# TensorE's image program without a loop, and a wave bank evicted ahead of the last x4 eviction

### Which function is being tuned?

```python
x = x + _L0_conv_ref(_gn(x), L0_conv_weights_real, L0_conv_weights_imag)          # 16 x 16 lowest modes, mixed over channels
x = x + _L1_conv_ref(_gn(x), L1_conv_coeff_real, L1_conv_coeff_imag, L1_conv_proj) # 32 x 32 lowest modes
x = x + _L2_conv_ref(_gn(x), L2_conv_W, L2_conv_b)                                 # 3 x 3, zero padding, bias
x = x + _L3_conv_ref(_gn(x), L3_conv_weight)                                       # 5 x 5 by FFT, reflected edges

def _gn(v, G=16, eps=1e-5):
    g = v.reshape(B_, G, C_ // G, H_, W_)
    m = jnp.mean(g, axis=(2, 3, 4), keepdims=True)
    s = jnp.var(g, axis=(2, 3, 4), keepdims=True)
    return ((g - m) / jnp.sqrt(s + eps)).reshape(v.shape)
```

### Which lines change?

TensorE's loop over images 1 to 14 becomes a Python loop, so that its program is written out and its semaphore waits are against constants. ScalarE's `wave_part(b + 2, 0)` now stands ahead of `take_x4(b, MAIN - 1)` at the end of conv5 of image b; `take_x3` keeps its own only for the first image. ScalarE keeps its loop, one iteration shorter, since image B - 2 has no second next image.

```diff
@@ def _(pe):
             image(0, False, True, True)
-            with pe.Fori(1, B - 1) as b:
+            for b in range(1, B - 1):
                 image(b, True, True, True)
             image(B - 1, True, True, False)
             image(B, True, False, False)
@@ def take_x3(b, with_prev, with_next):
-                if with_next:
+                if with_next and not with_prev:
                     wave_part(b + 1, 0)
@@
-            def conv5(b, with_prev, with_next):
+            def conv5(b, with_prev, with_next, with_second):
@@
                         normalise2(b + 1, at2, at2 % 2)
                         at2 += 1
+                    if with_second and s == MAIN - 1:
+                        wave_part(b + 2, 0)
                     take_x4(b, s)
@@
             take_x3(0, False, True)
-            conv5(0, False, True)
-            with act.Fori(1, B - 1) as b:
+            conv5(0, False, True, True)
+            with act.Fori(1, B - 2) as b:
                 take_x3(b, True, True)
-                conv5(b, True, True)
+                conv5(b, True, True, True)
+            take_x3(B - 2, True, True)
+            conv5(B - 2, True, True, False)
             take_x3(B - 1, True, False)
-            conv5(B - 1, True, False)
+            conv5(B - 1, True, False, False)
```

### What did one profiled run look like?

One profiled execution on the slowest core, in us unless ns is written; L12 is line 12 of the kernel. 1 busy time (PEld: TensorE's weight loads), 2 busy tenths in 40 slices (PEclk: granted clock), 3 DMA queues, 4 the chain that ended last, 5 costly groups with the idle time before them and its releaser, 6 DMA issues.

```text
span 4888.4 us, 215250 instructions
## 1 busy us (share of the span) xinstructions
PE 4555.3 (93%) x90444; PEld 3925.5 (80%) x90444; DVE 2894.2 (59%) x4989; ACT 3041.5 (62%) x5078; POOL 532.3 (11%) x840
## 2 busy tenths in 40 slices
PE   7899583799999999999999999999999999999999
PEld 7898561678888888888888888888888888888877
DVE  7877696565656565656565656565555555555631
ACT  7877463456666666666666666666666666666655
POOL 5555240000000000000000000000000000000000
PEclk8888655799999999999999999999999999999999
DMA  9888214132323232323232222323232323131312
GB/s 294 258 259 261 84 43 121 39 86 52 96 51 93 55 91 58 85 64 78 70 76 72 73 75 67 81 63 86 59 90 55 94 50 98 46 102 37 97 24 58
DMA packets 509772, 445.17 MB, mean 91 GB/s; under 512 B 104288, under 2 KB 506336, under 8 KB 508768
## 3 DMA queue, kind: packets, MB, share of 16 engines
q1 hardware_dynamic: 508832, 431.81, 32.6%
HBM read 289.05 MB, written 142.61 MB: 88 GB/s over the span
## 4 chain that ended last, share of the span: by engine, by line
PE 79%; issue 2%; DVE 1%; ACT 1%; SPq 0%; DMA 0%; DVEq 0%; ACTq 0%
PE bank L1171 75%; PE bank L1152 3%; PE bank L1141 1%; DVE x L1571 1%; ACT x L1470 0%; DVE n L1581 0%; DVE wave L1559 0%; ACT wave L1413 0%; SPq L141 0%; SPq L1056 0%; DMA x<-x_in 0%; SPq L132 0%; PE bank L1232 0%; PE bank L1239 0%; DMA spec_parts<-spectrum_dram 0%
## 5 line engine op out<-in xcount | busy, mean ns | idle before, releaser
L1171 PE MATMUL bank<-x,w 64*64 64x512 f16 x40320 | 2562.7, 378 | 1.5 <-ACT x L1456 1.3
L1171 PEld LDWEIGHTS bank<-x,w 64*64 64x64 f16 x40320 | 1807.3, 105 | 284.3 <-issue 25.6
L1470 ACT ACTIVATE x<-bank,const 64x256 f32<-64x256 f32 x1792 | 888.0, 496 | 681.1 <-PE bank L1171 662.7
L1571 DVE TENSOR_TENSOR x<-bank,x 64x256 f32<-64x256 f32 x2048 | 865.4, 423 | 741.4 <-PE bank L1152 707.9
L1171 PE MATMUL bank<-n,w 64*64 64x387 f16 x24768 | 1235.6, 328 | 33.7 <-issue 33.7
L1171 PEld LDWEIGHTS bank<-n,w 64*64 64x64 f16 x24768 | 1011.1, 106 | 169.7 <-issue 45.2
L1152 PE MATMUL bank<-waves_sb,wave 64*64 64x256 f16 x7680 | 1101.4, 268 | 0.0
L1152 PEld LDWEIGHTS bank<-waves_sb,wave 64*64 64x64 f16 x7680 | 802.9, 190 | 27.8 <-issue 0.4
L1595 DVE BATCH_NORM_STATS2 records_early<-x x576 | 312.9, 556 | 499.2 <-ACT x L1444 268.0
L1420 ACT ACTIVATE n<-x,rstd_b 128x512 f16<-128x512 f32 (+1 forms) x512 | 370.8, 724 | 334.3 <-DVE x L1571 334.3
L1366 POOL COPY x<-x (+2 forms) x512 | 93.2, 212 | 3359.5 <-ACT x L1444 3347.2
(11 more groups left out here) (165 smaller groups left out, 3273.0 us busy)
## 6 DMA issues: line engine op xcount, KB each, us to landing
x_chunk<-x_in SPq DMA_DIRECT2D x128, 1024.0 KB, 7.7
x<-x_in SPq DMA_DIRECT2D x1024, 128.0 KB, 2.7
y_out<-x SPq DMA_DIRECT2D x1024, 128.0 KB, 2.2
spec_parts<-spectrum_dram SPq DMA_DIRECT2D x256, 32.0 KB
coeff<-coeff_r_in SPq DMA_DIRECT2D x8, 512.0 KB, 3.8
coeff<-coeff_i_in SPq DMA_DIRECT2D x8, 512.0 KB, 4.6
spectrum_dram<-spec SPq DMA_DIRECT2D x16, 256.0 KB, 3.2
spectrum_dram<-diagonal SPq DMA_DIRECT2D x16, 256.0 KB, 3.4
```

The lines of the kernel that those rows point to most:

```text
L1171: return nc.tensor.matmul(out[halves(j), 0:rows * width], w[halves(r), wh, a, b, halves(j ^ (s & 1))], src[halves(r), row + a:row + a + ro ...
L1470: last = nc.scalar.activation(place[HALF * h:HALF * (h + 1), 2 * (s % 2):2 * (s % 2) + 2, xi:W:2], src[out_of, h], ACT.Identity, bias=cons ...
L1571: last = nc.vector.tensor_tensor(x2[u % 2][HALF * xi:HALF * (xi + 1), h:ROWS:2, :], bank[4 + u % 2][half, :].rearrange("p (j w) -> p j w", ...
```

### How long did it take before?

| | |
|---|---|
| median of 3 runs | 4888.45 us |
| lowest to highest | 4886.78 to 4891.25 us |
| time of the profiled execution | 4890.27 us |
| its span in the profile | 4888.4 us |
| mean granted TensorE clock | 0.938 |
| TensorE busy (matmuls) | 4555.3 us, 93% |
| ScalarE busy | 3041.5 us, 62% |
| VectorE busy | 2894.2 us, 59% |
| mean DMA | 91 GB/s |

### Faster or slower?

Run time went down by 1.8%.

| | before | after |
|---|---|---|
| median | 4889.65 us (4 runs) | 4803.18 us (4 runs) |
| lowest to highest | 4886.78 to 4891.25 us | 4801.47 to 4804.37 us |
| ratio after / before | | 0.9822, 95% interval 0.9811 to 0.9834 |
| span of the profiled execution | 4888.4 us | 4802.3 us |
| mean granted TensorE clock | 0.938 | 0.943 |

The kernel is 1.8% faster. First, from the page of the kernel after: the span and one engine's row, then the clock by slices, then the queue that brings TensorE's instructions (packets, MB, share).

What follows compares the result with a forecast made beforehand. TensorE was taken to bound the kernel from about 1,150 us on; 33.7 + 33.9 + 21 = 88.6 us off 4888.45 gave 4800 us. Predicted: 4801 us, 4782 to 4826 us 8 times in 10.

Steps and rivals of the forecast that it cites:

- The branch: TensorE near image boundaries: 13 stops with no releaser, 2.6 us each, are the loop's branch back; written out, 33.7 us go.
- The rival of a starved program: TensorE's written-out program: delivered less smoothly, say four 2.6 us stops an image, 146 us, giving 4946 us; slower given 0.04.
- The wave bank: Image boundaries: ScalarE's 1.20 us copy fits 2.14 us of idle time, so TensorE's 14 waits, 33.9 us, go.
- The clock: TensorE's granted clock falls behind the boundary stops; 1.5 us of lost full speed for 14, 21 us, was to return.
- no wait is left: Image boundary: with the copy moved ahead, the low part is ready before TensorE's stop and nothing on ScalarE is delayed.
- the first x3 eviction was to come 1.2 us earlier: ScalarE at the image boundary: with the wave copy moved ahead, its first x3 eviction comes 1.2 us earlier.
- the low part was to be ready 1.4 us behind the copy: VectorE at the boundary shown: idle during the copy too, so low part ready near 1897.3, before TensorE's stop at 1899.9.

### Why was the prediction right, and where a step of it was off?

**The main cause.** TensorE bounds the kernel from about 1150 us on, and it stopped twice at nearly each image boundary: 13 times 2.6 us for its own loop's branch back (33.7 us), and 14 times 2.4 us for the low part of the first wave bank (33.9 us). At these stops its clock dipped, worth 21 us. The change took nearly all of it away: stops fell from 67.6 to 4.9 us, and the clock loss from 23.2 to 2.2 us, together 83.7 us, or 81.7 without the 2 us of low clock inside the stops, of the 86.1 us between the two spans. The forecast was 88.6 us off and 4801 us; measured was 4803.18 us.

**The branch.** The prediction took the 13 stops with no releaser for the loop's branch back, because the loop of 14 images branches 13 times. That holds: the trace records the 13 branches taken, at 3.4 to 3.9 us each, and the one not taken, at 83 ns. With the bank moved and only images 8 to 14 left in the loop, 6 branches back, the kernel took 4824.56 us, between 4843.0 with 13 and 4803.2 with none, and these stops stood at just those six boundaries. It is not the waits against register values: all seven of these images have them, but the distance into the first one, with no branch back ahead of it, was 243.2 us, against 242.7 with constants. What the branch waits for is instructions, as far as packets tell: each one added 2.5 packets of about 16 KB to the instruction queue (660, 675 and 692 packets with 0, 6 and 13 branches). The Trainium skill, "Runtime: NRT & Kernel Launch", Instruction fetch mechanics, says that a taken branch to a target outside the window of pages held forces a DMA fetch of the target page before execution goes on; the packet counts, 2.5 more for each taken branch, and the 13 stops agree with it. The Trainium skill, "Advanced Engine Details and Errata", Control Flow Timing, lists a compare-and-branch at about 108 ns; here one not taken took 67 to 83 ns and one taken back over a whole image's program 3.3 to 3.9 us, and the measurement decides.

**The rival of a starved program.** The prediction named as its strongest rival that straight code would not be delivered as smoothly as a loop body. It did not happen: the two stops without a releaser that are left take 0.8 us in 3780 us, and the written-out program fetched less, not more: 660 packets against 692. The loop body, about a quarter of a millisecond long, was evidently being fetched anew at every turn anyway.

**The wave bank.** The prediction placed ScalarE's 1.20 us copy into its 2.14 us of idle time ahead of the last x4 eviction, with nothing delayed. That holds: the eviction behind it still waited 1.49 us for TensorE, and no wait for the bank is left. With this move alone the kernel took 4843.01 us, 45 us less than before.

**The clock.** The size was right, 21 us forecast and 21.0 us found by summing windows. Its parts were a little off both ways, which cancelled: 14 dips of 1.5 us were assumed, and the trace has 13 of about 1.7 us, two of them at one boundary. It was charged to the stops as a whole, and that does not split evenly: with only the branch stops taken away the clock loss stayed at 22.7 us, and with only the wave waits taken away it fell to 4.3 us, although 13 stops of 2.44 to 2.93 us were still there. In these kernels the clock's gain came with the moved bank, although five of the dips of before stood at a branch stop, and a reader of that trace alone would have charged them to it. It is no rule that branch stops keep the clock: with the bank moved and six branches left, three of the six stops had a dip. What decides it is open.

**What was off.** Three details about the other engines. First, "no wait is left": seven waits of TensorE for the first x3 eviction came instead, 4.1 us. ScalarE's loop branches back too, now between its last x4 and its first x3 eviction, and the gap there was 2.37 us in the boundary shown. Second, the first x3 eviction was to come 1.2 us earlier; measured from the end of the last x4 eviction it came 2.36 us after it, where it had been 1.96 us. Third, the low part was to be ready 1.4 us behind the copy, but VectorE was not free: it has a gap of 4.20 us with no releaser there, 56.0 us over 13 boundaries. Its own loop branches back at 1875.57 us, 5.9 us before the low part starts, and is the likely cause; it was not tried without. The low part was ready 3.5 us after the copy, at 1882.9 us, and TensorE wanted it at 1883.7. With ScalarE's loop written out too the seven waits were gone and the kernel took 4792.19 us, 8 to 11 us less. So the true price of the first miss in the forecast was more than the 4.1 us of waits, and most of it stood in no row of waits.

**Why the parts do not add up.** The written-out loop alone gave 36 us (4851.53 us) and the moved bank alone 45, 81 in all, against 85 to 86 for both. With the loop alone the wave waits grew by 8.1 us, as did ScalarE's gap ahead of the copy, where its own branch stands, from 10.7 to 18.9 us; the copy is what TensorE waited for. Moving the copy ahead of the branch took the gap out of its way. The 8.1 us are more than the 4 to 5 that are missing in the sum, and why the gap is longer when TensorE does not branch is open.

### What carries over to other kernels?

Count the stops without a releaser on the engine that bounds the kernel and compare the number with the branches of its loop; if they agree, the mean stop times the count is about what writing the loop out returns, and the instruction queue's packets show whether the loop body was being fetched anew at each turn anyway. If the trace records the branch, its duration says so directly. Then look at the other engines' loops: a branch there is free while they are ahead, and a reordering that takes their slack away makes it a wait. A short copy that another engine needs goes into the idle time ahead of the last piece of work, not behind it.

### What did the runs show of the hardware that I had not expected?

- The same length of stop did not cost the same clock. Branch stops of 2.44 to 2.93 us had a dip once in 13 boundaries (one of 2.60 us), with six branches three times in six; with TensorE's loop alone written out, ten waits of 2.63 to 3.96 us for the wave bank had one, and four of 1.67, 2.80, 2.93 and 3.24 us had none. What distinguishes them is open.
- A written-out program of 14 images moved less instruction data than the loop: 10.81 MB against 11.34.
- A compare-and-branch of TensorE took 3.3 to 3.9 us when it was taken back over an image's program, and 0.07 to 0.08 us when it was not taken. A loop that turns once is close to free: 4800.57 us with 14 of them, 4803.18 without, and its waits compare with constants.
- 165 register operations an image, for waits against register values, cost TensorE at most about 0.5 us: 243.2 us into the first looped image, 242.7 without a loop.
- Taking away one engine's branch returned about 0.9 us per image (mean distance of images 242.9 to 242.0 us) where the profile recorded waits for only 4.1 us in 12 branches.
